# A deformable sampling kernel: VectorE makes the next tile's one-hot blocks between the last three products of a tile

## The edit

The eight one-hot blocks of the next tile no longer stand behind the last product of the tile. Three of them stand behind the product at place 5, three behind the product at place 6, and two behind the last one, at place 7. The wait for the copied rows moves with the first block, and the signal to TensorE stays on the eighth.

```diff
+MATCHED = {5: range(0, 3), 6: range(3, 6), 7: range(6, T)}
...
-            def one_hot(x):
-
-                wait_alone(dve, x_rowscp, PARTS * (x + 1))
-                for i in range(T):
+            def one_hot(x, blocks=range(T)):
+
+                if blocks[0] == 0:
+                    wait_alone(dve, x_rowscp, PARTS * (x + 1))
+                for i in blocks:
                     done = V.tensor_scalar(onehot[:, i, :], rows16.rearrange("p a n -> p (a n)"), pixel[:, i:i + 1], None,
                                            ALU.is_equal)
-                done.then_inc(x_onehot, 1)
+                if blocks[-1] == T - 1:
+                    done.then_inc(x_onehot, 1)
...
                                                 weights(g * K, K), ALU.mult).then_inc(g_free[place], 1)
+                                if PLACE[g] in MATCHED and not last:
+                                    one_hot(tile + 1, MATCHED[PLACE[g]])
                                 continue
...
-                        if not last:
-                            one_hot(tile + 1)
                         if not last_pair:
                             stage(tile + 2, s)
```

## The computation

```python
def _dcn_sample(v, deform, weights):        # 8 groups g, 9 taps k, 32 channels c
    px, py = ww + deform[..., 0], hh + deform[..., 1]
    x0, y0 = jnp.floor(px), jnp.floor(py)
    ...
    samp = gather(y0, x0) * (wy0 * wx0)[..., None] + gather(y0, x0 + 1) * (wy0 * wx1)[..., None] \
         + gather(y0 + 1, x0) * (wy1 * wx0)[..., None] + gather(y0 + 1, x0 + 1) * (wy1 * wx1)[..., None]
    return jnp.einsum('bhwgkc,bhwgk->bhwgc', samp, weights)

x = x + _L0_conv_ref(_ln_c(x), ...)
t = t + _L0_ffn_ref(_ln_t(t), ...)          # 8 experts, top 2
x = x + _L1_conv_ref(_ln_c(x), ...)         # projections, _dcn_sample, output projection
t = t + _L1_ffn_ref(_ln_t(t), ...)
```

## The kernel as it stood

| | |
|---|---|
| time, median of 3 runs | 3169.4 us (3168.11 to 3173.22) |
| time of the profiled execution | 3181.81 us |
| span of the profiled execution | 3180.1 us |
| PE (TensorE matmul) busy | 2503.8 us (79%) |
| DVE (VectorE) busy | 2003.8 us (63%) |
| POOL (GpSimd) busy | 1825.6 us (57%) |
| ACT (ScalarE) busy | 994.1 us (31%) |
| chain that ended last, by engine | PE 44%; issue 21%; DVE 18%; POOL 6%; POOLq 5%; ACT 3% |
| one-hot blocks, L1307 | 512 instructions, 515 ns mean, 225.4 us in all |

### Its profile

The page is one execution under the profiler, slowest core; times in us unless marked ns, Lnnn a source line. Parts: engine busy times, 40 slices in busy tenths (PEclk is TensorE's granted clock), DMA queues, the critical chain, the costliest instruction groups (busy, mean ns, idle before and its releaser), DMA issues.

```text
span 3180.1 us, 75754 instructions
## 1 busy us (share of the span) xinstructions
PE 2503.8 (79%) x23970; PEld 2159.3 (68%) x24002; DVE 2003.8 (63%) x3284; ACT 994.1 (31%) x1421; POOL 1825.6 (57%) x1719
## 2 busy tenths in 40 slices
PE   3666687367969896999699969896989698969767
PEld 2333246366868786888688868786888687868766
DVE  7999315643685568556855685568556855685635
ACT  1332004112333233333333334232333333333122
POOL 0000002477667767776777677757776777765771
PEclk9878798678989898999899989898999899989979
DMA  4101110111211122222212211222122212221110
GB/s 104 40 26 40 44 40 31 44 46 51 86 45 45 49 60 77 49 52 75 64 48 52 87 50 47 50 64 69 48 53 83 58 48 50 74 66 39 47 49 16
DMA packets 86908, 171.98 MB, mean 54 GB/s; under 512 B 44397, under 2 KB 48915, under 8 KB 84297
## 3 DMA queue, kind: packets, MB, share of 16 engines
q0 software_dynamic: 54816, 111.46, 14.0%
q1 hardware_dynamic: 22592, 50.90, 4.5%
q10 hardware_dynamic: 8986, 3.81, 0.6%
HBM read 134.59 MB, written 31.46 MB: 52 GB/s over the span
## 4 chain that ended last, share of the span: by engine, by line
PE 44%; issue 21%; DVE 18%; POOL 6%; POOLq 5%; ACT 3%; DMA 1%; DVEq 1%; ACTq 0%; SPq 0%
PE psum L647 10%; PE psum L539 9%; PE psum L664 8%; POOL arena L419 6%; PE psum L548 5%; PE psum L504 4%; PE psum L628 3%; PE psum L529 2%; POOLq L431 2%; POOLq L435 2%; ACT arena L845 1%; PE psum L530 1%; DVE arena L1334 1%; POOLq L433 1%; DVE arena L1183 1%
## 5 line engine op out<-in xcount | busy, mean ns | idle before, releaser
L419 POOL DMA_INDIRECT arena<-corner_table,arena x1699 | 1804.9, 1062 | 810.5 <-issue 657.7
L647 PE MATMUL psum<-ident,arena 128*128 128x128 f32 x4608 | 616.2, 287 | 117.6 <-DVE arena L1334 106.1
L1334 DVE TENSOR_TENSOR arena<-arena 128x1152 f32<-128x1152 f32 x448 | 582.6, 1353 | 186.9 <-POOLq L404 149.5
L647 PEld LDWEIGHTS psum<-ident,arena 128*128 128x128 f32 x4608 | 536.1, 149 | 165.8 <-issue 163.4
L664 PE MATMUL psum<-arena 128*128 128x128 f16 x9216 | 553.5, 224 | 89.7 <-issue 66.4
L664 PEld LDWEIGHTS psum<-arena 128*128 128x128 f16 x9216 | 544.7, 100 | 101.9 <-issue 89.0
L539 PEld LDWEIGHTS psum<-w,arena 128*128 128x128 f32 x4096 | 527.8, 193 | 107.1 <-ACT arena L845 52.5
L539 PE MATMUL psum<-w,arena 128*128 128x64 f32 x4096 | 517.8, 272 | 34.7 <-ACT arena L845 34.7
L845 ACT ACTIVATE arena<-psum,b1T,w1scale 128x512 f32<-128x512 f32 x512 | 383.8, 776 | 227.5 <-PE psum L548 226.0
L884 ACT ACTIVATE arena<-psum 128x384 f16<-128x384 f32 x192 | 94.1, 490 | 868.0 <-PE psum L617 856.3
L392 POOL MEMSET arena<- 128x16128 f32 x1 | 13.5, 13540 | 481.9 <-DVE scaling L1389 481.9
(11 more groups left out here) (232 smaller groups left out, 2758.8 us busy)
## 6 DMA issues: line engine op xcount, KB each, us to landing
corner_table<-arena SPq DMA_DIRECT2D x64, 448.0 KB
arena<-corner_table,arena POOLq DMA_INDIRECT x1699
arena<-c_dft SPq DMA_DIRECT2D x16, 1024.0 KB, 4.8
arena<-L_ffn_W ACTq DMA_DIRECT2D x4, 512.0 KB
out_dram<-X SPq DMA_DIRECT2D x8, 256.0 KB
w<-L_ffn_W ACTq DMA_DIRECT2D x2, 512.0 KB
arena<-c_taps SPq DMA_DIRECT2D x1, 392.0 KB
wout<-L_conv_out_w ACTq DMA_DIRECT2D x4, 64.0 KB
```

Source lines behind the costliest of these rows:

```text
L419: pool.indirect_dma_start(out=ring[:, slot, k, :], out_offset=None, in_=table_rows_of[parity], in_offset=bass.IndirectOffsetOnAxis(ap=ista ...
L647: mm = nc.tensor.matmul(P_TA[g // 4][:, g % 4 * P:(g % 4 + 1) * P], prod[:, slot, k, :], ident[:, :], start=(k == 0), stop=(k == K - 1), i ...
L1334: V.tensor_tensor(prod[:, slot].rearrange("p k (q c) -> p (k q) c", q=4), ring[:, place].rearrange("p k (q c) -> p (k q) c", q=4), weights ...
```

## Forecast, written ahead of the run

TensorE and VectorE alternate on the chain, GpSimd's gathers hold it only in some stretches; 13 to 16 of 32 pairs at about 2.1 us give 27 to 34 us, central +30 us: 3199 us, between 3178 and 3220.

## On the chip

The kernel now needs 3.0% more time.

| | before | after |
|---|---|---|
| time, median | 3168.76 us (3163.72 to 3173.22) | 3264.05 us (3262.35 to 3264.86) |
| ratio | | 1.0301, 95% interval 1.0283 to 1.0318 |
| span of the profiled execution | 3180.1 us | 3260.6 us |
| PE, DVE, POOL busy | 2503.8, 2003.8, 1825.6 us | 2541.0, 2005.3, 1841.5 us |

The kernel became 95.3 us slower, while VectorE did the same work.

The account below looks back on a forecast made before the run.

Parts of the forecast that it names:

- The mechanism of the second tile: Second tile: TensorE sums five groups without a gap; last sum 1.65 us later, perhaps 2.0 waiting for copied rows.
- the count of pairs that pay and the price of each: 13 to 16 of 32 pairs, set by TensorE and VectorE, lose about 2.1 us each: 27 to 34 us.
- The first tile: First tile of a pair: TensorE's 2.22 us stand is split up, not saved; picks start some 0.4 us later.
- strongest way to the other side: Faster picks without the 2.22 us stand, and picks up to 2.6 us sooner in gather-bound pairs: about 3155 us; faster 0.06.

## Looking back

### Why the prediction had the direction right and the size wrong

The prediction was slower by 30 us, 3199 us in a range of 3178 to 3220; the kernel took 3264.05 us, 95.3 us more than before (ratio 1.0301, 1.0283 to 1.0318).

**The main cause** is the second tile of each pair. There TensorE went through the last five sums without a gap, reaching the last one 1.05 us after VectorE had its product, and the projection followed at once. The one-hot blocks behind the last product were off the path, since the next tile's picks come only after other work. The change puts six of the eight blocks in front of the last product. It ends 2.95 us later (2.6 of blocks, 0.29 of waiting for rows), and the projection 2.23 us later or more, in 25 of 32 pairs. Of the 80.5 us between the two traces, 59.4 lie between the second tile's first pick and the addition of its output, 17.4 in the first tiles. With the blocks split in the second tile alone the kernel took 67 us more (ratio 1.0212, 1.0164 to 1.0260). Other delays of the last product fit the same account: 1.29 us later (three blocks moved ahead of it) cost the second tile 0.57 us and the kernel 14 us (1.0043); 2.58 us later (six blocks, all between the last two products) cost it 1.86 us, with a ratio of 1.0262. In all three cases the loss is the delay less 0.72 us. So it is the end of the last product that counts, and the delay of the product at place 6 is not needed for the loss.

**The mechanism of the second tile** was predicted: no gap between sums, the last sum late by 1.65 us, 2.0 with a wait for rows. It measured 2.23 us. The prediction let the last sum end 1.1 us behind its product; it ends 1.32 us behind, as it begins after 0.15 us and takes 1.17 us from a wait, against 0.99 in an unbroken row of sums.

**The step that failed** is the count of pairs that pay and the price of each. The prediction took 13 to 16 of 32 pairs at 2.1 us and held the rest to be paced by gathers, going by 149.5 us of waits for gathers in the whole run. Of those waits, 85.9 us lay between 590 and 900 us and 44.4 us behind 2790 us; in between there were only three places with 6.3 to 6.6 us each, such as these two rows of VectorE's timeline before:

```profile
2031.92 1.36 DVE L1334 TENSOR_TENSOR arena<-arena 128x1152 f32<-128x1152 f32 x1 [4.95 <-POOLq L404]
2034.90 1.36 DVE L1334 TENSOR_TENSOR arena<-arena 128x1152 f32<-128x1152 f32 x1 [1.62 <-POOLq L404]
```

For 245 us in front of them the chain of waits had run through GpSimd, and the path through TensorE and VectorE was ahead by just these 6.6 us: room for three pairs at 2.2 us, no more. The traces, taken pair by pair from the start of a pair's first picks to that of the next, show it. The 19 pairs outside such stretches lost 66.4 us, 3.5 us each. The nine pairs in the three stretches lost 17.3 us together, where the prediction had about nothing. The two pairs at either end of the sampling gained 3.5 us together (the last one taken to the addition of its output). That is 80.1 of the 80.5 us between the traces. At the predicted 2.1 us the 19 pairs would have lost 40 us, so the price counts as much as the number. Of their 3.5 us, 0.85 lie in the first tile (predicted: 0.4), 2.36 behind the second tile's picks (predicted: 1.65 to 2.0) and the rest in slower picks and between pairs. The profiled execution of before was 13 us above its median, which is most of what is missing to 95.3 us.

**The first tile** was predicted to lose 0.4 us: the 2.22 us in which TensorE stood for the blocks would be split up and not saved. That holds at the full clock, where the picks started only 0.2 us later. But with the split in the first tile alone the kernel took 34 us more (1.0107, 1.0074 to 1.0140), 1.1 us a pair. Part of it is TensorE's clock. Of the 22 pairs in which neither gathers nor the experts blur the picture, 12 had a slow last sum: behind two gaps of 1.38 us, in which TensorE waited for products, the granted clock fell from 1.00 to 0.50 (2.4 to 1.2 GHz), the last sum took up to 2.15 us instead of 1.17, and the picks behind it up to 10.2 us instead of 8.2. The prediction's strongest way to the other side had the clock working the other way, with faster picks once the 2.22 us stand was gone; with the change the sets of picks that took over 8.4 us rose from 6 to 11 of 22. The Trainium skill, page "TensorE: Matmul & The Clock Gate", section "What's actually happening", says that the low clock is the default and that activity releases the higher one; the trace agrees as far as the two levels and the direction go.

**What stays open.** With both gaps filled by transposes whose result nobody reads, the split in the first tile alone still cost 24 us (1.0074, 1.0051 to 1.0097), 18 us more than the kernel before with its own gap filled (1.0017, 0.9995 to 1.0040), though no last sum and no picks were slow in the 22 pairs. The intervals of the filled and the unfilled split overlap, so how much of the 34 us is the clock is not settled. The later start of the picks, 0.2 us in 32 pairs, is 6 us and does not account for the rest. Gathers that come later can be part of it: between 900 and 2790 us VectorE waited 30.7 us for them with the filled split, against 21.3 with the unfilled one, 19.2 before and 19.0 with only the gap of before filled. No run separates this from the rest. Executions of the kernel before lay between 3163.72 and 3194.25 us, so terms of 10 us can't be told apart in the time.

**What the wait in front of the picks was worth.** TensorE's 66.4 us of waiting for the blocks, 2.1 us in each of 32 pairs, are gone from the list of waits, and its wait for products rose from 106.1 to 230.3 us. The Trainium skill, page "Perfetto Trace Analysis", section "Optimization Strategies", advises to work on the engine that holds up the matmul engine where that one idles; here VectorE was that engine, but its work only changed places, and these two waits of TensorE together grew by 58 us.

### What to carry to other kernels

When work moves in front of an instruction that another engine waits for, look up how long the other engine took to come for that result. Here it came 1.05 us late; 0.33 us of that went into a start from a wait, 0.72 us were free, and all beyond was paid wherever that engine set the pace. Work behind the last product is free where the next consumer comes late, so one order for both tiles of a pair suits only one of them. A chain that runs through an engine for 245 us does not say how much room the path beside it has: the wait at its end (6.6 us) does.

### What the runs showed of the hardware

TensorE's granted clock fell behind short gaps, and not each time. With the split in the first tile alone, two gaps of 1.38 us around a sum of 1.17 us were followed by a slow last sum (over 1.3 us; up to 2.15 at a granted clock of 0.50) in 12 of 22 pairs. One gap of 2.67 us in front of the last sum, with six blocks between the last two products, was followed by one in 19 of the 21 pairs that had it. The 2.22 us stand of the kernel before left the picks behind it at full speed (8.20 us) in 16 of 22. With the gaps filled by transposes whose result nobody reads, the picks took 8.20 us in all 22. A set of nine sums' transposes (128x128, fp32) took 0.99 us in an unbroken row and 1.17 us when it started from a wait.
